# Experts' tiles: the down product gives tokens on the output partitions

### What does this kernel compute?

```python
h = jax.nn.relu(jnp.einsum('th,ehf->tef', xf, w1) + b1)      # 8 experts, 128 -> 512
y = jnp.einsum('tef,efh->teh', h, w2) + b2                   # 512 -> 128
out = jnp.einsum('te,teh->th', gates, y)                     # two gates per token are not zero
return out.reshape(bsz, seq, hid)
...
x = x + _L1_ffn_ref(_layernorm(x, axis=-1), ...)
```

### What was edited?

The down product swaps its operands: a block of 128 tokens of the hidden chunk is the stationary operand and the expert's 128 columns of weights are moved, so the sum has tokens on the partitions. Each chunk then takes two matmuls of 128 columns, one per block, and the two blocks have a PSUM bank each. The bias is now a row across the free axis: VectorE adds it from a table `bias2` (128 x 1024 float32, the 8 experts' rows repeated on every partition, loaded once), block by block into `whole`, and then weighs `whole`. The transposes back and ScalarE's bias pass are gone. To hold `bias2`, the four weight tiles become one tensor, and the first of the two load-back tiles is that tensor.

```diff
@@ -1359,23 +1359,25 @@
             run(pool, slot)
 
 
-def relu_experts(nc, ctx, sem, sb, ps, w, routed, returned, out, listed_early, listed, spare):
+def relu_experts(nc, ctx, sem, sb, ps, w, b2, routed, returned, out, listed_early, listed, spare):
 
 
     X = sb["x"]
-    HT, YT, TI, TO = ps[0:2], ps[2:4], ps[4], ps[5]
+    HT, YT, TI = ps[0:2], ((ps[2], ps[5]), (ps[3], ps[6])), ps[4]
     tile_src, tile_w, tile_b = sb["tile_src"], sb["tile_w"], sb["tile_b"]
     NX, NY, NW = 8, 4, 4
 
     def buf(name, shape, dt=F32):
         return ctx.enter_context(nc.sbuf_tensor(f"relu_{name}", shape, dt))
 
-    w_tile = [buf(f"w_tile{i}", [P, 2 * F1]) for i in range(NW)]
+    w_tiles = buf("w_tiles", [P, NW * 2 * F1])
+    w_tile = [w_tiles[:, i * 2 * F1:(i + 1) * 2 * F1] for i in range(NW)]
+    bias2 = buf("bias2", [P, E1 * D])
     slots = [buf(f"slots{i}", [P, TB, ROW]) for i in range(NX)]
-    back = [buf("back0", [P, B * D]), spare[0]]
+    back = [w_tiles, spare[0]]
     s = [x[:, 0:TT] for x in spare[1]]
     hidden = [buf(f"hidden{i}", [P, TT]) for i in range(C1)]
-    y_t = [x[:, 0:TB, :].rearrange("p b d -> p (b d)") for x in spare[2]]
+    whole = [x[:, 0:TB, :] for x in spare[2]]
     y = [buf(f"y{i}", [P, TB, P]) for i in range(NY)]
 
     transposed = sem("transposed")
@@ -1383,7 +1385,7 @@
     slots_in = [sem(f"slots_in{i}") for i in range(NX)]
     s_done = sem("s_done")
     hidden_made, hidden_done = sem("hidden_made"), sem("hidden_done")
-    y_summed, y_t_done, y_back, y_done = sem("y_summed"), sem("y_t_done"), sem("y_back"), sem("y_done")
+    y_summed, y_whole, y_done, bias2_in = sem("y_summed"), sem("y_whole"), sem("y_done"), sem("bias2_in")
     y_sent = [sem(f"y_sent{i}") for i in range(NY)]
     back_in, x_added, stored = [sem(f"back_in{i}") for i in range(NG // 2)], sem("x_added"), sem("stored")
 
@@ -1425,17 +1427,11 @@
             i = C1 * t + c
             pe.wait_ge(hidden_done, i + 1)
             if c == 0 and t - 1 > 0:
-                pe.wait_ge(y_t_done, t - 1)
-            pe.matmul(YT[t % 2][:, 0:TT], w_tile[t % NW][:, F1 + c * P:F1 + (c + 1) * P], hidden[i % C1][:, :],
-                      start=c == 0, stop=c == C1 - 1).then_inc(y_summed, 1)
-
-        def transpose_out(t):
-            pe.wait_ge(y_t_done, t + 1)
-            if t > 0:
-                pe.wait_ge(y_done, t)
+                pe.wait_ge(y_whole, TB * (t - 1))
             for b in range(TB):
-                mm = pe.transpose(TO[:, b * P:(b + 1) * P], y_t[t % 2][:, b * P:(b + 1) * P], sb["ident"][:, :])
-            mm.then_inc(y_back, 1)
+                mm = pe.matmul(YT[t % 2][b][:, 0:P], hidden[i % C1][:, b * P:(b + 1) * P],
+                               w_tile[t % NW][:, F1 + c * P:F1 + (c + 1) * P], start=c == 0, stop=c == C1 - 1)
+            mm.then_inc(y_summed, 1)
 
         transpose_in(0)
         for t in range(N_TILES):
@@ -1447,11 +1443,8 @@
                     down(t - 1, c + 2)
                 if c == 1 and t + 1 < N_TILES:
                     transpose_in(t + 1)
-                if c == 2 and t > 0:
-                    transpose_out(t - 1)
         for c in range(2, C1):
             down(N_TILES - 1, c)
-        transpose_out(N_TILES - 1)
 
     def scalar(act):
         def rectify(t, c, r):
@@ -1462,25 +1455,13 @@
             act.activation(hidden[i % C1][:, :], HT[i % 2][:, 0:TT], ACT.Relu,
                            bias=sb["cols"][:, bass.ds(r + (COL_RELU + c), 1)]).then_inc(hidden_done, 1)
 
-        def add_bias(t, r):
-            act.wait_ge(y_summed, C1 * (t + 1))
-            if t - 1 > 0:
-                act.wait_ge(y_back, t - 1)
-            act.activation(y_t[t % 2][:, :], YT[t % 2][:, 0:TT], ACT.Identity,
-                           bias=sb["cols"][:, bass.ds(r + (COL_RELU + C1), 1)]).then_inc(y_t_done, 1)
-
         act.wait_ge(listed_early, 3)
-        r_before = None
         for t in range(N_TILES):
             if t == N_EARLY:
                 act.wait_ge(listed, 3)
             r = act.value_load(tile_b[0:1, t:t + 1], min_val=0, max_val=(E1 - 1) * (C1 + 1))
             for c in range(C1):
                 rectify(t, c, r)
-                if c == 1 and t > 0:
-                    add_bias(t - 1, r_before)
-            r_before = r
-        add_bias(N_TILES - 1, r_before)
         for i in range(NY):
             act.wait_ge(y_sent[i], 16 * TB * len(range(i, N_TILES, NY)))
         load_back(act, 1)
@@ -1495,14 +1476,24 @@
             dve.tensor_copy(s[t % 2][:, :], TI[:, 0:TT]).then_inc(s_done, 1)
 
         def weigh(t):
-            dve.wait_ge(y_back, t + 1)
+            if t == N_EARLY:
+                dve.wait_ge(listed, 3)
+            e = dve.value_load(tile_w[0:1, t:t + 1], min_val=0, max_val=(E1 - 1) * P)
+            dve.wait_ge(y_summed, C1 * (t + 1))
+            if t - 1 > 0:
+                dve.wait_ge(y_done, t - 1)
+            for b in range(TB):
+                dve.tensor_tensor(whole[t % 2][:, b, :], YT[t % 2][b][:, 0:P], bias2[:, bass.ds(e, D)], ALU.add)                    .then_inc(y_whole, 1)
+            dve.wait_ge(y_whole, TB * (t + 1))
             if t >= NY:
                 dve.wait_ge(y_sent[t % NY], 16 * TB * (t // NY))
-            dve.tensor_tensor(y[t % NY][:, :, :], TO[:, 0:TT].rearrange("p (b d) -> p b d", d=P),
+            dve.tensor_tensor(y[t % NY][:, :, :], whole[t % 2],
                               slots[t % NX][:, :, P + 1].unsqueeze(2).broadcast_to([P, TB, P]), ALU.mult)\
                 .then_inc(y_done, 1)
 
         keep_slots(0)
+        dve.wait_ge(listed_early, 3)
+        dve.wait_ge(bias2_in, 16)
         for t in range(N_TILES):
             if t + 1 < N_TILES:
                 keep_slots(t + 1)
@@ -1544,6 +1535,7 @@
             sp.dma_start(slots[t % NX][:, :, :], routed[bass.ds(row, TT), :].rearrange("(b p) r -> p b r", p=P))\
                 .then_inc(slots_in[t % NX], 16)
 
+        sp.dma_start(bias2[:, :], b2).then_inc(bias2_in, 16)
         sp.wait_ge(listed_early, 3)
         for t in range(NW):
             load_weights(t)
...
@@ -2601,7 +2593,7 @@
     return {
         "w_xattn1": w_xattn1,
         "mask_by_row": rows_of(mask.reshape(-1)), "mask_by_col": mask.T,
-        "w_ffn0": w_ffn0, "w_ffn1": w_ffn1,
+        "w_ffn0": w_ffn0, "w_ffn1": w_ffn1, "b2_ffn1": rows_of(i["L1_ffn_b2"].reshape(-1)),
         "x": i["x"], "ctx_768": i["ctx_768"],
         "weights": np.concatenate(w, 1),
         "cols": np.stack(cols, 1),
```

More of the change, by code:

```diff
@@ L1716, in latent_attention @@
         SENT = 16 * 2 * GB
-        tiles = relu_experts(nc, ctx, tile_sem, sb, ps, t["w_ffn1"], routed, returned, out, listed_early, listed,
+        tiles = relu_experts(nc, ctx, tile_sem, sb, ps, t["w_ffn1"], t["b2_ffn1"], routed, returned, out, listed_early, listed,
                              (mask_rows, kq, unit))
```

### Where does the old version spend its time?

The page is one execution under the profiler, slowest core; times in us unless marked ns, Lnnn a source line. Parts: engine busy times, 40 slices in busy tenths (PEclk is TensorE's granted clock), DMA queues, the critical chain, the costliest instruction groups (busy, mean ns, idle before and its releaser), DMA issues. The chain is left out here.

```text
span 1320.5 us, 30228 instructions
## 1 busy us (share of the span) xinstructions
PE 1098.8 (83%) x10619; PEld 807.0 (61%) x10619; DVE 887.8 (67%) x2152; ACT 675.9 (51%) x1306; POOL 792.4 (60%) x895
## 2 busy tenths in 40 slices
PE   1799997888888886799969999993898886599992
PEld 0466665565555555566645666662888885488881
DVE  3588887479999995666626787773899886322223
ACT  2355544335555443355434665645888763255651
POOL 4788875545655552444436677754887686755542
PEclk9999999569999998699987999996899897699996
DMA  9930000000000000000000000000000003377665
GB/s 345 381 120 1 2 2 7 9 16 16 16 16 16 16 10 1 1 1 1 0 1 1 2 2 2 2 2 19 13 14 8 14 28 95 109 209 208 190 188 194
DMA packets 51556, 75.20 MB, mean 57 GB/s; under 512 B 13118, under 2 KB 31683, under 8 KB 51152
## 3 DMA queue, kind: packets, MB, share of 16 engines
q1 hardware_dynamic: 43344, 60.57, 14.7%
q0 software_dynamic: 4544, 8.47, 1.9%
q10 hardware_dynamic: 3520, 4.23, 0.9%
HBM read 40.37 MB, written 31.70 MB: 55 GB/s over the span
## 5 line engine op out<-in xcount | busy, mean ns | idle before, releaser
L630 DVE TENSOR_REDUCE maxes<-bank 128x8 f32<-128x1024 f32 x192 | 233.4, 1215 | 47.0 <-PE bank L422 45.6
L557 ACT ACTIVATE self_probs<-bank 128x1024 f32<-128x1024 f32 x128 | 129.0, 1022 | 45.8 <-PE bank L454 45.3
L1525 POOL DMA_INDIRECT returned<-relu_y,relu_slots x78 | 76.3, 978 | 68.2 <-DVE relu_y L1501 53.5
L1462 ACT ACTIVATE relu_hidden<-bank,cols 128x256 f32<-128x256 f32 x156 | 73.8, 473 | 77.0 <-PE bank L1421 77.0
L788 POOL TENSOR_TENSOR self_k_hi_m<-self_kq_hi,const 128x512 fp32r<-128x512 f32 x64 | 66.5, 1039 | 73.4 <-ACT self_kq_hi L585 73.4
L564 ACT ACTIVATE self_neg_max<-bank 128x512 fp32r<-128x512 f32 x64 | 38.2, 596 | 135.7 <-PE bank L467 135.7
L1421 PE MATMUL bank<-latent_kq,relu_w_tile 128*128 128x256 f32 x312 | 94.9, 387 | 0.5 <-DVE latent_kq L1495 0.5
L1429 PE MATMUL bank<-relu_hidden,relu_w_tile 128*128 128x256 f32 x312 | 93.2, 382 | 0.0
L1495 DVE COPY latent_kq<-bank 128x256 f32<-128x256 f32 x39 | 16.5, 424 | 99.9 <-PE bank L1411 99.9
L636 DVE TENSOR_SCALAR bank<-bank 128x1024 f32<-128x1024 f32 x64 | 78.2, 1223 | 3.3 <-PE bank L442 3.3
L2406 POOL DMA_INDIRECT routed<-latent_rows,latent_place_i x64 | 62.6, 978 | 24.4 <-issue 22.8
(11 more groups left out here) (404 smaller groups left out, 3393.0 us busy)
## 6 DMA issues: line engine op xcount, KB each, us to landing
relu_w_tile<-in_w_ffn SPq DMA_DIRECT2D x39, 512.0 KB, 3.7
routed<-blank SPq DMA_DIRECT2D x1, 19760.0 KB, 61.0
relu_slots<-routed SPq DMA_DIRECT2D x39, 130.0 KB, 3.2
x_all<-in_x SPq DMA_DIRECT2D x8, 256.0 KB, 8.3
x_before<-x_all SPq DMA_DIRECT2D x8, 256.0 KB, 2.3
relu_back<-returned SPq DMA_DIRECT2D x4, 512.0 KB, 7.9
latent_mask_rows<-returned ACTq DMA_DIRECT2D x4, 512.0 KB, 8.6
self_ctx_in<-in_ctx SPq DMA_DIRECT2D x8, 192.0 KB, 2.4
```

Source lines behind the costliest of these rows:

```text
L557: act.activation(probs[n % 2][:, 2 * pair:2 * pair + 2, :, :].rearrange("p u j q -> p (u j q)"), T[:, 2 * pair * GT:(2 * pair + 2) * GT], ...
L630: dve.tensor_reduce(out.rearrange("p j u -> p u j"), S.rearrange("p (u j k) -> p u j k", u=2, j=U), AX.X, ALU.max, negate=True).then_inc(m ...
L1462: act.activation(hidden[i % C1][:, :], HT[i % 2][:, 0:TT], ACT.Relu, bias=sb["cols"][:, bass.ds(r + (COL_RELU + c), 1)]).then_inc(hidden_d ...
L1525: pool.indirect_dma_start(returned[:, :], bass.IndirectOffsetOnAxis(ap=slots[t % NX][:, b, P:P + 1].bitcast(I32), axis=0), y[t % NY][:, b, ...
```

### What were the times without the change?

| | before |
|---|---|
| time, median of 3 (us) | 1326.7 (1324.22 to 1327.21) |
| profiled execution (us) | 1322.4 |
| its span (us) | 1320.5 |
| TensorE matmul busy (us, share) | 1098.8 (83%) |
| TensorE weight load busy (us, share) | 807.0 (61%) |
| VectorE busy (us, share) | 887.8 (67%) |
| ScalarE busy (us, share) | 675.9 (51%) |
| GpSimd busy (us, share) | 792.4 (60%) |
| mean granted TensorE clock | 0.917 |

### What did the forecast say?

The prediction took the tiles stage to be bound by TensorE. Transposes 8.6 us saved, minus 1.2 us for shorter down products, plus 0.4 us at the last tile's end made 7.8 us less: 1318.9 us, range 1315.5 to 1325.5.

### Faster or slower?

Change in run time: -0.43%.

| | before | after |
|---|---|---|
| time, median of 20 runs (us) | 1326.51 (1321.63 to 1333.71) | 1321.19 (1315.1 to 1327.85) |
| ratio after to before | | 0.9957, 95% interval 0.9939 to 0.9975 |
| one tile, steady part (us) | 3.90 | 3.73 |
| first input transpose of the tiles stage (us) | 1139.2 | 1144.3 |
| first load-back issued (us) | 1300.7 | 1298.9 |

What follows compares the result with a forecast made beforehand.

Steps and rivals of the forecast that it cites:

- TensorE alone sets the stage's pace: Tiles stage: TensorE busy 136.42 of 136.42 us, 3.90 us a tile; VectorE, ScalarE, GpSimd and DMA do not set the pace.
- the transposes hold the chain for 0.22 us a tile: Two turning-back transposes per tile, removed: held TensorE's chain 0.22 us each tile, 8.6 us saved in 39 tiles.
- cutting the down products costs about 1.2 us: Each down product becomes four 128-column records, each behind its own weight load: likeliest 1.2 us lost, part of 2.8 us.
- The estimate per load: Weight loads of the short down products: 0.1125 us per load, from sixteen loads in 1.87 us and eight in 0.97.
- the last tile's end gives 0.4 us: End of the last tile: two additions and a weighing take about 1.0 us instead of 1.42 us, 0.4 us saved.
- no new wait arises at the loads of the hidden tile: Loads of hidden-tile halves come after ScalarE made them, two steps later in TensorE's order: no new wait expected.
- the slower side would come by records of 0.139 us: Doubled loads not hidden behind 128 columns: a tile gains 0.49, loses 0.22 us, about 1337 us; chance of slower 0.06.

### Why was the prediction right, and by how much each term was off?

Main cause: the two transposes that turned each tile's result back stood on TensorE's chain in full, and they are gone. Taken out of the kernel before alone, they brought a tile from 3.90 to 3.68 us, the tiles stage (from its first input transpose to the first load-back) from 161.5 to 152.2 us, and the whole time from 1326.17 to 1316.67 us (ratio 0.9935, 0.9904 to 0.9966). Two transposes per tile put into the changed kernel took its gain away (1325.4 us, ratio to the kernel before 1.0007, 0.9974 to 1.0039). Against this gain stands a small loss of about 2 us: each down product is now cut into four records of 128 columns instead of two of 256.

| tiles stage, us (one tile, us) | with transposes back | without |
|---|---|---|
| long down products | 161.5 (3.90), the kernel before | 152.2 (3.68) |
| short down products | 162.8 (3.945), or 163.2 (3.945) in the kernel before with each product cut in two | 154.6 (3.73), the change |

The steps, one by one:

- That TensorE alone sets the stage's pace, and other engines' work may move freely: right. It is busy 97.02 of 97.02 us after the change, and the chain of waits never leaves it. With the transposes and the short products both there, a tile takes 3.945 us whether ScalarE adds the bias, as in the kernel before with its products cut in two, or VectorE does, as in the changed kernel with transposes put back.
- That the transposes hold the chain for 0.22 us a tile, 8.6 us in all: right. In the kernel before they were worth 9.3 us of stage with their share at the last tile's end, in the changed one 162.8 - 154.6 = 8.2 us.
- That cutting the down products costs about 1.2 us, a part of the 2.8 us that the loads' pace would give at 0.1125 us a load: mis-sized. It measured 0.05 us a tile, 39 x 0.05 = about 2.0 us: 3.945 against 3.90 with the transposes, 3.73 against 3.68 without. The mechanism was right: a short record waits for a weight load, and the loads come about 0.111 us apart, against 0.108 us for 128 columns. With 64 columns in place of 128, a tile still took 3.69 us, and not the 2.87 us that the columns would give. The estimate per load was close, 0.1125 against 0.111 us; what failed was to suppose that only a part of what the loads' pace adds would show.
- That the last tile's end gives 0.4 us: right, 0.48 us.
- That no new wait arises at the loads of the hidden tile: right. The chain shows none, and cutting the down products of the kernel before in two, with the expert's weights still loaded and the hidden tile moved, costs the same 0.05 us a tile.
- That the slower side would come by records of 0.139 us: it did not, they cost 0.111. The figure was eight records' 1.11 us from the first start to the last end, divided by eight, and so it held the last record's length. With 0.27 us for that one, the mean of its line, the starts lie about (1.11 - 0.27) / 7 = 0.12 us apart.

The terms as measured make 8.5 - 2.0 + 0.5 = 7.0 us, and the stage became 6.9 us shorter. The forecast was 7.8 us less, 1318.9 us; the median is 1321.19 us, 5.3 us less than that of the kernel before beside it, and the ratio says 5.7 us (3.3 to 8.1). Whether anything outside the stage takes the remaining 1.2 us cannot be settled: the interval holds 7.0 us. In the three profiled executions of kernels with the bias table and the joined weight tensor the stage starts at 1144.3, 1146.4 and 1150.6 us, and in the three without them at 1139.2, 1141.3 and 1136.0 us. Single executions differ much: the profiled one of the kernel before took 1322.4 us, 4.1 us below the median, and that of the changed kernel 1320.6, 0.6 us below. By the ratio the part outside the stage grew by 6.9 - 5.7 = 1.2 us, -1.2 to 3.6 by its interval, so a shift of 5 us in all executions is not in the whole times. A smaller one is not ruled out: no kernel with the new table and the old products was run.

### What carries over to other kernels?

Where TensorE's records run back to back, as here, count a chain's time in records: in these traces a run of records goes at the larger of its columns' time and its weight loads'. With full float32 loads about 0.111 us apart and 128 columns at 0.108 us the two are almost equal, so this product could be turned around to spare a transpose for 0.05 us a tile, but cutting the columns to 64 saved only another 0.04 us. And a stage's own time, from its first to its last event in the trace, decides small changes that whole times cannot: here the stage told 6.9 us from 9.3 us while single executions of the kernel before scatter by 12 us (1321.63 to 1333.71).

### What did the runs show of the hardware?

Phases whose text is the same in all kernels take different times well ahead of the change. L422 is a matmul of the first attention phase. Its last start there was at 493.8 us in the execution of the kernel before with its down products cut in two, and at 506.0 us in that of the changed kernel with half the columns moved; the two rows are of these kernels:

```profile
L422 PE MATMUL bank<-self_k_hi_m,self_kq_hi x256: 382/393/792, 43.0 to 493.8; 32*128 32x512 f32 x128
```

```profile
L422 PE MATMUL bank<-self_k_hi_m,self_kq_hi x256: 382/463/792, 43.4 to 506.0; 32*128 32x512 f32 x128
```

The first starts agree within 0.4 us, the last differ by 12.2 us, and the median record is 393 ns in one and 463 ns in the other. The tiles stage then starts at 1136.0 and at 1150.6 us. The granted clock of TensorE differs there: between 200 and 300 us it was 0.74 in the first and 0.71 in the second, between 300 and 400 us 1.00 and 0.98. The profiled executions of before and after show 0.73 and 0.71, and 1.00 and 0.98, with 4.9 us between them. What makes the clock differ, and whether it explains the whole of the spread, was not tried.
